# Gates computed inside the attention loop, and expert rows added to the output by accumulating DMA

## The diff under test

The gate tiles move into the attention loop, five query tiles behind the one in work (`LAG = 5`), the last five after it. Every token has a slot: those that no expert keeps take slots that other experts leave free, so `xk_slots` holds 4096 rows and is no longer cleared. The raw gate row, with the token's row number and its keep flag (0 or 1), is scattered to the same slot in `gate_slots`. `x1` is stored to the output as a base, and its buffer shrinks to two batches. Each expert loads its 256 gate rows, takes their sigmoid, multiplies them by `y` and the keep flag, and two indirect DMAs, issued by GpSimd after the second chunk of the next expert, add them to the output's rows. The weight buffer has 8 units in place of 4. The loops over batches are unrolled.

```diff
-    RAW = 4
     UNITS = 8
+    RAW = UNITS
     KU = UNITS // 2
-    RES = 8
     POOL_UNITS = (2, 3)
     DVE_SQUARE = 5
-    EARLY = 4
+    LAG = 5
+    GW = D + 2
+    PAD = 8
     assert (D, J, FC, CT, E) == (512, 8, 8, 2, 16)
-
-    xk_dram = nc.dram_tensor("xk_slots", (2 * N, D), F32, kind="Internal").ap()
-    y_dram = nc.dram_tensor("y_slots", (N + 1, D), F32, kind="Internal").ap()
+    assert N == E * CAP
+
+    xk_dram = nc.dram_tensor("xk_slots", (N, D), F32, kind="Internal").ap()
+    g_dram = nc.dram_tensor("gate_slots", (N, GW), F32, kind="Internal").ap()
...
+            def store_base(b):
+                sp.dma_start(out_v[b], x1_of(b)).then_inc(based, 16)
...
                 sp.wait_ge(x1_ok, J * b)
+                store_base(b - 1)
                 load_row(b)
-
-            with sp.Fori(1, B - 1) as b:
-                batch_loads(b, False)
-            batch_loads(B - 1, True)
+                if b < B - 1:
+
...
+            def load_gates(e):
+                sp.dma_start(g_row[:], g_dram[bass.ds(e * CAP, CAP), :].rearrange("(t p) d -> p t d", p=P)
+                             ).then_inc(ld_grow, 16)
...
+            def expert_loads(e, first):
+                sp.wait_ge(*((t_done, MT(0, 1) + 1) if first else (r_blocks, e)))
+                load_rows(e + 1)
+                for u in range(UNITS):
+                    if u == KU and not first:
+                        next_gates(e)
+                    wait_lo(sp, e, u)
+                    load_unit(e + 1, u)
+
+            def next_gates(e):
+                for q in added:
+                    sp.wait_ge(q, 16 * e)
+                load_gates(e)
+
+            expert_loads(0, True)
             with sp.Fori(1, E - 1) as e:
-                expert_loads(e, False, False)
-            expert_loads(E - 1, False, True)
-
-            def batch_results(b, ahead, last=False):
-                for k in range(J - ENDS if last else J):
...
+            def sigmoids(e):
+                act.wait_ge(ld_grow, 16 * (e + 1))
+                nc.scalar.activation(g_row[:, :, 0:D], g_row[:, :, 0:D], ACT.Sigmoid).then_inc(r_ok, 1)
...
+                    if s + 1 >= LAG and i < J - 1:
+                        gate_split(s + 1 - LAG)
+                    if s + 2 >= LAG:
+                        shifted_rows(s + 2 - LAG)
+
+            for b in range(B):
+                batch(b)
...
+            def weigh(e):
+
+                for t in range(CT):
+                    dve.wait_ge(y_done, CT * e + t + 1)
+                    dve.wait_ge(r_ok, e + 1)
+                    if not (isinstance(e, int) and e == 0):
+                        dve.wait_ge(added[t], 16 * e)
+                    stt(ry[:, t, :], ps[:, 6 + t, :], g_row[:, t, D + 1:D + 2], g_row[:, t, 0:D], ALU.mult, ALU.mult
+                        ).then_inc(ry_ok, 1)
...
                 for u in range(KU):
                     unit_split(e, u)
+                weigh(e - 1)
                 if not last:
                     row_blocks(e + 1, False)
...
-            def scale_y(b, k):
-                j = gate_tile(b, k)
-                dve.wait_ge(gate_ok, b * J + k + 1)
-                dve.wait_ge(y_here[j], 16 * (b + 1))
-                tt(y_got[:, j, :], y_got[:, j, :], gate_at(b, k), ALU.mult).then_inc(scaled, 1)
...
+            weigh(E - 1)
...
+            def scatter_gate(n):
+                b, j = gate_tile(n)
+                at = b * J + j
+                if n >= 2:
+                    pool.wait_ge(g_stored[n % 2], 16 * (n // 2))
+                nc.gpsimd.tensor_copy(g_sb[:, n % 2, D:D + 2].bitcast(I32), id_keep[:, at, :]).then_inc(id_copied, 1)
+                pool.wait_ge(id_copied, n + 1)
+                pool.wait_ge(g_out, n + 1)
+                settle()
+                pool.indirect_dma_start(
+                    out=g_dram, out_offset=bass.IndirectOffsetOnAxis(ap=scat_idx[:, at:at + 1].bitcast(U32), axis=0),
+                    in_=g_sb[:, n % 2, :], in_offset=None).then_inc(g_stored[n % 2], 16)
...
+                    if J * b + i + 1 >= LAG and not (last and i == J - 1):
+                        scatter_gate(J * b + i + 1 - LAG)
...
+            for n in range(NT - LAG, NT):
+                scatter_gate(n)
+                if n - (NT - LAG + 1) in range(len(POOL_UNITS)):
+                    u = POOL_UNITS[n - (NT - LAG + 1)]
+                    pool.wait_ge(w_hi, WH(0, u) + 1)
+                    tt(wu_lo[:, u, :], w_raw[:, u, :], wu_hi[:, u, :].bitcast(F32), ALU.subtract
+                       ).then_inc(w_lo_pool, 1)
+
+            def add_y(e):
+                for t in range(CT):
+                    pool.wait_ge(ry_ok, CT * e + t + 1)
+                    settle()
+                    pool.indirect_dma_start(
+                        out=out_rows,
+                        out_offset=bass.IndirectOffsetOnAxis(ap=g_row[:, t, D:D + 1].bitcast(U32), axis=0),
+                        in_=ry[:, t, :], in_offset=None, compute_op=ALU.add).then_inc(added[t], 16)
 
             def hidden(e, first):
                 for f in range(FC):
@@ -1128,77 +1072,22 @@
                     pool.wait_ge(h_hi_ok, n + 1)
                     tt(h_lo[:, f, :], hsq[:, f % 2, :], h_hi[:, f, :].bitcast(F32), ALU.subtract
                        ).then_inc(h_lo_ok, 1)
-
-            def store_y(e):
-                for t in range(CT):
-                    pool.wait_ge(y_copied, CT * e + t + 1)
-                    settle()
-                    pool.dma_start(y_dram[bass.ds(e * CAP + t * P, P), :], y_out[:, t, :]).then_inc(y_stored[t], 16)
+                    if f == 1 and not first:
+                        add_y(e - 1)
 
             hidden(0, True)
+            pool.wait_ge(based, 16 * B)
             with pool.Fori(1, E) as e:
-                store_y(e - 1)
                 hidden(e, False)
-            store_y(E - 1)
...
-            def gather(j):
-                pool.indirect_dma_start(
-                    out=y_got[:, j, :], out_offset=None, in_=y_dram,
-                    in_offset=bass.IndirectOffsetOnAxis(ap=idx_now[:, j:j + 1].bitcast(U32), axis=0)
-                ).then_inc(y_here[j], 16)
...
+            add_y(E - 1)
...
+            def transpose_xr(n):
+                pe.wait_ge(xr_ok, n + 1)
+                if n:
+                    pe.wait_ge(g_t_lo, n if n < NT - LAG else n - 1)
+                for c in range(DC):
+                    op = nc.tensor.transpose(gate_t_bank(n)[:, c * P:(c + 1) * P],
+                                             xr[:, n % 2, c * P:(c + 1) * P], ident[:])
+                op.then_inc(g_t_done, 1)
+
+            def gate_product(n):
+                pe.wait_ge(g_t_lo, n + 1)
+                if n:
+                    pe.wait_ge(g_out, n if n < NT - LAG else n - 1)
+                for c in range(DC):
+                    op = mm3(gate_bank(n), xrT_hi[:, n % 2, c * P:(c + 1) * P], xrT_lo[:, n % 2, c * P:(c + 1) * P],
+                             wrT_hi[:, c, :], wrT_lo[:, c, :], c == 0, c == DC - 1)
+                op.then_inc(g_done, 1)
+
+            def batch(b):
+                if b:
+                    transpose_x(b, 0, False)
                     values(b - 1, J - 1)
-                transpose_x(b, 1, first)
+                transpose_x(b, 1, False)
                 z_tiles(b, 0)
-                scores(b, 0)
-                if first:
-                    pe.wait_ge(wv_lo_ok, 1)
-                v_tiles(b)
-                for i in range(1, J):
+                for i in range(J):
+                    n = J * b + i - LAG
+                    if n >= 0:
+                        if i == 3:
+                            pe.wait_ge(row_ok, b + 1)
+                        transpose_xr(n)
                     scores(b, i)
-                    values(b, i - 1)
-                    if i == 3:
+                    if n >= 0:
+                        gate_product(n)
+                    if i == 0:
+                        if b == 0:
+                            pe.wait_ge(wv_lo_ok, 1)
+                        v_tiles(b)
+                    if i == 2:
                         mean_row(b)
+                    if i:
+                        values(b, i - 1)
+                    if b == 0 and i < 2:
+                        wr_transposes(2 * i)
+                        wr_transposes(2 * i + 1)
                     if i == JH - 1:
                         z_tiles(b, 1)
...
+            pe.wait_ge(out_free, PV(B - 1, J - 1) + 1)
             with pe.Fori(1, E) as e:
                 expert_out(e - 1)
                 hidden(e, False)
-                pe.wait_ge(y_copied, CT * e)
-
-
-            expert_out_half(E - 1, 0)
-            transpose_xr(EARLY, EARLY, xr, True)
...
-            with pe.Fori(2, NT // 4) as q:
-                for k in range(4):
-                    transpose_xr(4 * q + k, k, xr, False)
-                    gate_product(4 * q + k - 1, (k - 1) % 4, False)
```

(146 more changed lines are left out.)

590 lines of the change are left out of this document (243 added, 347 removed).

## The program it belongs to

```python
# x: (4, 1024, 512) float32; D = 512; 16 experts, w_key (16, 512, 1024), w_value (16, 1024, 512)
A2 = einsum('bqd,bkd->bqk', X2 @ Wq2 + bq2, X2 @ Wk2 + bk2) / sqrt(D)
x1 = x + (softmax(A2) - alpha / S) @ V          # softmax(A1) is uniform: X1 is one row per batch
xprev = concatenate([cond[:, None], x1[:, :-1]], axis=1)
xk = x1 + (xprev - x1) * time_maa_k             # into the experts
xr = x1 + (xprev - x1) * time_maa_r             # into the gate
e_idx = token_ids * 5099 % 16
pos = rank of the token among those of its expert;  keep = pos < 256
slot = where(keep, e_idx * 256 + pos, dropped)
h = square(relu(expert_in @ w_key)); expert_out = h @ w_value
out = x1 + sigmoid(xr @ w_recept.T) * (expert_out[slot] if keep else 0)
```

## Baseline

| Quantity | Value |
|---|---|
| Median of 3 runs | 1126.02 us |
| Span of the profiled execution | 1125.0 us |
| PE busy | 1052.8 us (94%) |
| VectorE, ScalarE, GpSimd busy | 780.1, 557.2, 628.2 us |
| PE idle for `xr` of the gates, after the experts | 20.2 us in 17 waits |
| PE idle for `h_lo` of GpSimd, in the experts | 3.9 us in 15 waits |
| PE idle for `wu_lo` of VectorE, in the experts | 7.7 us in 15 waits |
| `y_slots<-y_out`, issue to landing | 5.8 us median, 32 issues |
| Indirect gathers `y_got<-y_slots`, on GpSimd | 32, mean 1261 ns, 24.4 us idle before them in all |

### Its profile

One profiled execution on the slowest core, in us unless ns is written; L12 is line 12 of the kernel. 1 busy time (PEld: TensorE's weight loads), 2 busy tenths in 40 slices (PEclk: granted clock), 3 DMA queues, 4 the chain that ended last, 5 costly groups with the idle time before them and its releaser, 6 DMA issues.

```text
span 1125.0 us, 17264 instructions
## 1 busy us (share of the span) xinstructions
PE 1052.8 (94%) x5376; PEld 878.1 (78%) x5376; DVE 780.1 (69%) x1184; ACT 557.2 (50%) x1104; POOL 628.2 (56%) x608
## 2 busy tenths in 40 slices
PE   7999999999999999999987999999999999998773
PEld 5787878888788887888867888888888888785552
DVE  5567674566735667366786777876787877589996
ACT  3334453343523445343563677677776777522221
POOL 1016665526654366533564665566665666658777
PEclk9999999999999999999998999999999999999997
DMA  7370113001230013001214666766667765443434
GB/s 254 124 298 1 48 59 148 1 1 47 73 133 0 9 38 149 19 0 46 84 66 150 225 205 223 232 234 213 203 224 228 245 212 186 131 127 120 127 112 159
DMA packets 80394, 144.91 MB, mean 129 GB/s; under 512 B 5721, under 2 KB 40537, under 8 KB 78825
## 3 DMA queue, kind: packets, MB, share of 16 engines
q1 hardware_dynamic: 71400, 116.18, 30.7%
q0 software_dynamic: 8384, 27.28, 7.0%
q10 hardware_dynamic: 576, 1.05, 0.2%
HBM read 109.88 MB, written 34.62 MB: 128 GB/s over the span
## 4 chain that ended last, share of the span: by engine, by line
PE 55%; POOL 16%; issue 13%; DVE 10%; ACT 3%; DMA 1%; POOLq 1%; SPq 0%; ACTq 0%; DVEq 0%
PE ps L1198 18%; PE ps L1200 18%; PE ps L1199 18%; POOL hsq L1126 6%; POOL h_lo L1129 4%; DVE ps L791 3%; POOL res L1177 2%; POOL y_got L1151 2%; POOL idx_now L1181 1%; DVE prob_t L832 1%; DVE neg_max L827 1%; ACT h_hi L611 1%; ACT relu L609 1%; DVE pT_lo L698 1%; DMA x_in<-in_x 1%
## 5 line engine op out<-in xcount | busy, mean ns | idle before, releaser
L698 DVE TENSOR_TENSOR wu_lo<-w_raw,wu_hi 128x1024 fp32r<-128x1024 f32 x126 | 163.0, 1313 | 62.0 <-ACT wu_hi L472 61.6
L1198 PE MATMUL ps<-xe_hi,wu_hi 128*128 128x256 f32 x512 | 144.9, 283 | 1.1 <-DVE xe_lo L698 1.1
L1200 PE MATMUL ps<-xe_hi,wu_lo 128*128 128x256 f32 x512 | 144.9, 283 | 0.0
L1199 PE MATMUL ps<-xe_lo,wu_hi 128*128 128x256 f32 x512 | 144.9, 283 | 0.0
L472 ACT ACTIVATE wu_hi<-w_raw 128x1024 fp32r<-128x1024 f32 x128 | 132.5, 1052 | 22.4 <-DMA w_raw<-in_L_cond_w_key 21.8
L1126 POOL TENSOR_TENSOR hsq<-relu 128x256 f32<-128x256 f32 x112 | 128.1, 1144 | 23.0 <-ACT relu L609 22.9
L1041 POOL TENSOR_TENSOR x<-x,b_row 128x512 f32 (+1 forms) x31 | 40.0, 1290 | 158.1 <-DVE b_row L850 108.3
L504 ACT ACTIVATE ps<-prob_t 32x256 f32<-32x256 f32 (+1 forms) x288 | 101.9, 354 | 47.7 <-DVE prob_t L832 44.3
L791 DVE COPY ps<-prob_t 32x256 f32<-32x256 f32 (+1 forms) x288 | 114.9, 399 | 5.0
L1198 PE MATMUL ps<-wu_hi,h_hi 128*128 128x512 f32 x256 | 103.5, 404 | 11.6 <-DVE wu_lo L698 7.7
L1198 PE MATMUL ps<-v_hi,pT_hi 128*128 128x512 f32 x256 | 100.6, 393 | 6.1 <-DVE pT_lo L698 6.1
(11 more groups left out here) (174 smaller groups left out, 2525.3 us busy)
## 6 DMA issues: line engine op xcount, KB each, us to landing
w_raw<-in_L_cond_w_key SPq DMA_DIRECT2D x64, 512.0 KB, 3.5
w_raw<-in_L_cond_w_value SPq DMA_DIRECT2D x64, 512.0 KB, 5.3
x_in<-in_x SPq DMA_DIRECT2D x8, 1024.0 KB, 5.1
x<-in_x SPq DMA_DIRECT2D x4, 2048.0 KB, 9.5
xk_slots<-dx SPq DMA_DIRECT2D x1, 8192.0 KB, 30.0
xrow<-xk_slots SPq DMA_DIRECT2D x16, 512.0 KB, 7.0
y_slots<-y_out POOLq DMA_DIRECT2D x32, 256.0 KB, 5.8
out<-res SPq DMA_DIRECT2D x28, 256.0 KB, 2.0
```

The costliest lines, as they stand in the source:

```text
L698: tt(out, in_, hi_part.bitcast(F32), ALU.subtract).then_inc(done, 1)
L1198: nc.tensor.matmul(out, l_hi, r_hi, start=start, stop=False)
L1199: nc.tensor.matmul(out, l_hi, r_lo, start=False, stop=False)
L1200: return nc.tensor.matmul(out, l_lo, r_hi, start=False, stop=stop)
```

## Measured

Run time went up by 6.2%.

The changed kernel took 1196.45 us (median of 4 runs, 1193.72 to 1197.52) against 1125.94 us before: a ratio of 1.062, with a 95% interval from 1.060 to 1.0639. The profiled execution took 1193.72 us, its span 1192.0 us.

The account below looks back on a forecast made before the run. TensorE was taken to set the pace in attention, sharing it with GpSimd in the experts. From 1126 us, 38 off (122 and 6 off, 90 added) and 48 added gave 1136, taken as 1134 us, within 1102 to 1154 us.

Parts of the forecast that it names:

- Removed last stage, less the new end: Behind the experts: a 131 us stage of gates and results goes, a 9 us tail of one expert comes, 122 us off.
- 28 gate tiles in attention: TensorE in attention: 12 matmuls and 4 transposes a tile, 3.2 us each, add 90 us, as it has no idle time.
- Fewer small waits: Gate products fill small waits and eight weight buffers remove some waits for weights: together perhaps 6 us off.
- Issues in GpSimd's chain, 15 experts: GpSimd in the experts has no slack; two accumulating issues lengthen each expert by about 3.2 us, 15 times: 48 us.
- another 2 us off: From the sum of 1136 us to 1134 us, as part of GpSimd's slow operations may fall into the issues.
- the relief that the prediction hoped for: GpSimd's slow operations (1.6 against 0.6 us) fall into issues; if larger, 1 us per expert remains, about 1103 us; faster: 0.37.
- The path by which it expected the loss: In the experts TensorE waits briefly for GpSimd's last low part, so a longer GpSimd chain lengthens every expert, about 3.2 us.
- VectorE and GpSimd have room for their share: In attention VectorE is at 60% and GpSimd at 47%, so their share of the gate work fits; no time added.

## Review

### Why the prediction was wrong

**The cause of the loss.** The forecast was 1134 us, within 1102 to 1154 us; the kernel took 1196.45 us. The change gave back 126.1 us at the end and spent 193.1 us ahead of it, 67.0 us more. About 100 us of that are the gate products moved into attention. The rest are three losses. The largest is in the experts, 60.0 us over 14 periods: two indirect issues of GpSimd, early in the chain that feeds an expert's second product, with what follows from them, and a smaller part from VectorE's order. The second is a sum that waited for the token slots, 24.7 us up to the first expert. The third is a longer first expert, 8.4 us. With the adds moved behind that chain (and given row numbers of their own), the multiplication by the gates behind the row moves, and the sum ahead of its wait, the kernel took 1120.54 us, against 1196.45 us as changed and 1127.17 us for the kernel before on that chip.

| Term | Forecast, us | Measured, us |
|---|---|---|
| Removed last stage, less the new end | -122 | -126.1 |
| 28 gate tiles in attention | +90 | +100.0 |
| Fewer small waits | -6 | not seen |
| Issues in GpSimd's chain, 15 experts (measured over 14 periods) | +48 | +60.0 |
| Sum behind the token slots | none | +24.7 |
| First expert | none | +8.4 |
| Sum | +10 | +67.0 |

The forecast took another 2 us off, to 1134 us.

**The removed last stage: right.** Forecast were 131 us off and 9 us for the new end, 122 us net. By the marks of the last expert's first square the end became 126.1 us shorter. The forecast took a gather at 1000.9 us for the first; the first stood at 995.3 us. The start of the stage, about 994 us, is not moved by that.

**GpSimd in the experts: the place right, the price too low and the path another.** The prediction said that GpSimd had no slack in an expert and that two issues inside its chain would lengthen each by 3.2 us, 48 us in all. (Its own terms, 1.3 us and 0.4 us for each, make 3.4 us.) The period grew by 4.3 us, 60.0 us in 14 periods. The issues took 1.6 and 2.6 us in the expert read, 4.6 us with the idle time before them. Yet GpSimd's chain grew only from 14.7 to 17.3 us: the relief that the prediction hoped for, fewer slow operations, did come. The path by which it expected the loss, TensorE waiting for GpSimd's last low part, hardly changed (3.9 us before, 5.8 us after). The delay went another way. ScalarE waited up to 5.0 us for a low part, and the high part of a weight unit, which stands behind that wait in ScalarE's order, came late. TensorE then waited 47.0 us in all for the low parts of weight units, against 7.7 us before. With plain stores at the same place, which took 0.58 and 0.54 us and neither added the rows nor put them to their tokens, the kernel took 1156.3 us, 40.1 us less. That run also shows a term that the prediction didn't have, the clock: of the 30.7 us saved over 13 experts, 22.5 us were TensorE's busy time, at a mean clock of 1.00 instead of 0.93. In these experts each stop of about 2.5 us brought a stretch at the lower clock, 1.2 GHz. The issues are not the only part of the 60.0 us. The multiplication by the gates stood ahead of the transpose and the moves of the next rows on VectorE, and so made them wait for the end of the last expert: ScalarE's first rectified chunk came 3.7 us after the expert's first matmul, against 2.2 us before. Moving it alone gave 9.6 us, 5.6 us of it in the 14 periods. Its own share isn't isolated further.

The Trainium skill, "DMA: Bandwidth & Descriptors", section "SWDGE vs HWDGE vs iDMA", lists accumulation during a DMA as possible only for DMAs issued from GpSimd. No run here tried another engine; the runs show only that the place of the adds in GpSimd's order matters.

**"VectorE and GpSimd have room for their share": right in the middle of attention, wrong at its start.** This was read from busy shares in the middle of attention, and there it held: in a batch of 164.6 us with 8 gate tiles TensorE was idle for 2.0 us, before for 1.6 us in 137.5 us. The search for slots had no term in the forecast, and in the first batch the order decided. The kernel has to find free slots for the tokens that are dropped, VectorE ends that at 95.2 us, and GpSimd waited for it before it summed the value rows, although the sum doesn't use it. The sum ended at 115.8 us, 15.9 us later than before the change. TensorE's row product, which needs it and stands one query tile earlier than before, waited 27.3 us, and the clock was low until 3 us behind the wait. With GpSimd's wait placed behind the sum the kernel took 1172.8 us, 23.7 us less.

**The gates' price: 10 us too low.** Forecast were 90 us for 28 tiles, 3.2 us each, from 0.224 us for a matmul and an estimated 0.14 us for a transpose, which no row showed. In the middle of attention a tile cost 3.4 us (164.6 against 137.5 us for a batch with 8 tiles). In a tile of the second batch the twelve matmuls took 2.79 us and the four transposes 0.35 us, 0.09 us each; the rest lies in the neighbouring products. 28 tiles at 3.4 us are 95 us. With the wait placed behind the sum, the first expert's first matmul came 100.0 us later than before the change. The 5 us between are not traced to one cause; in that run the second batch starts 19.2 us later than before the change, more than three gate tiles and the transposes of the gate's weights, which now stand in the first batch, would take at these prices.

**The 6 us from fewer waits: absent.** Waits for `wu_lo`, the low part of a weight unit, rose from 7.7 to 47.0 us. More weight buffers don't help where the split of a weight unit stands on ScalarE behind a wait for GpSimd. In the first expert a new order costs 8.4 us: the load of the second expert's rows stands behind the load of gate rows, which waits for the last scatter of a gate; VectorE waited 11.0 us for these rows. This was read from the trace, and no run took it away.

**What the expectations got wrong.** Moving the adds behind GpSimd's chain was expected to bring the kernel to 1115 to 1135 us. By itself it made it slower, 1325.8 us. The load of the next gate rows waited until the adds had landed, 5.3 us after an issue, and the loads of weights and rows waited behind that load. With row numbers of their own for the adds, which takes this wait away, the kernel still took 1212.9 us, because the product's buffer had to wait for the same landing, now 8.3 us as it ran beside loads of weights. Only with the multiplication behind the row moves as well was the landing hidden: VectorE's wait for it fell from 90.2 to 8.3 us. An accumulating DMA has two prices in this kernel: its issue, in GpSimd's order, and its landing, for each buffer that it reads. With the three edits together 1085 to 1105 us were expected and 1120.5 us measured, because 13.7 us stayed in 14 periods, 8.0 us in the first expert, and the gates cost 100 instead of 90 us.

### What to carry to other kernels

Work that is moved off the end pays the price of the place where it lands: 28 gate tiles cost 100 us here and the removed stage gave 126 us, which leaves little for anything else. Before an issue is placed on an engine, look whether the chain it enters has slack in one period, and which in-order engine behind it holds other work: here a delay of GpSimd reached TensorE through ScalarE's weight splits, and the lower clock nearly doubled its price (29.9 us of idle time and 26.2 us of longer busy time over 13 experts). Busy shares from the middle of a stage say nothing on its start, where a sum that stood behind indices it doesn't use cost 23.7 us: for each wait ask what needs it.

### What the runs showed of the hardware

Two indirect issues in a row took 1.58 and 2.60 us in the expert read; the 32 of the kernel took 1.55 to 2.61 us, and the gathers of the kernel before 1.26 us in the mean. A plain issue from GpSimd took 0.54 to 0.58 us at the same place. Adds landed 5.1 us (median) after an issue in the middle of GpSimd's chain, and 5.3 us behind the chain with no load of weights beside them. Beside loads of key weights they landed after 8.3 us, and with the three edits after 7.3 us. The lower clock came with or right behind each stop of about 2.5 us in the 13 experts of the changed kernel. With plain stores, where the stops were 1.5 us or shorter, the mean clock of 13 experts was 1.00. With the three edits, stops of 2.1 us were followed by the lower clock in some experts and not in others. Four fp32 transposes of 128x128 between products took 0.35 us at a granted clock of 1.00.
